# First stage: gate columns and denominator sums on ScalarE, the low part of value-key on GpSimd

**Trace summary.** One profiled execution on the slowest core, in us unless ns is written; L12 is line 12 of the kernel. 1 busy time (PEld: TensorE's weight loads), 2 busy tenths in 40 slices (PEclk: granted clock), 3 DMA queues, 4 the chain that ended last, 5 costly groups with the idle time before them and its releaser, 6 DMA issues.

```text
span 1860.1 us, 32932 instructions
## 1 busy us (share of the span) xinstructions
PE 1741.6 (94%) x11383; PEld 1562.7 (84%) x11383; DVE 1215.1 (65%) x2981; ACT 871.8 (47%) x1642; POOL 1010.6 (54%) x1395
## 2 busy tenths in 40 slices
PE   7999997599999998999999999998899999999994
PEld 7988896489999986898898888897788888888884
DVE  5788888644444465667767767778566756657664
ACT  4354543433333333556656656644344445444452
POOL 5367788531111044564676676635556666565664
PEclk9999998799999997999999999999899999999998
DMA  3212222332222156010222223101325234242340
GB/s 127 91 68 68 101 81 92 115 100 88 93 91 90 61 155 165 26 45 24 76 44 67 76 41 70 47 25 70 133 81 160 81 111 130 81 150 92 96 139 23
DMA packets 102629, 161.56 MB, mean 87 GB/s; under 512 B 14956, under 2 KB 74820, under 8 KB 101348
## 3 DMA queue, kind: packets, MB, share of 16 engines
q1 hardware_dynamic: 87028, 116.86, 19.5%
q0 software_dynamic: 15472, 43.05, 8.7%
HBM read 123.31 MB, written 36.55 MB: 86 GB/s over the span
## 4 chain that ended last, share of the span: by engine, by line
PE 54%; POOL 10%; DVE 6%; ACT 4%; issue 4%; DMA 1%; SPq 1%; POOLq 0%; DVEq 0%; ACTq 0%
PE c_ps L119 7%; PE c_ps L120 7%; PE c_ps L121 7%; PE b_ps L119 6%; PE b_ps L120 6%; PE b_ps L121 6%; PE c_ps L134 4%; PE c_ps L135 4%; PE c_ps L136 4%; POOL c_more_turned L1854 2%; POOL c_shared_place L1854 1%; PE c_ps L2384 1%; ACT c_shared_place L2053 1%; DVE c_neg_max L2201 1%; POOL c_shared_place L1862 1%
## 5 line engine op out<-in xcount | busy, mean ns | idle before, releaser
L1952 POOL TENSOR_TENSOR c_place<-c_shared_place,c_place 128x512 fp32r<-128x512 f32 x214 | 275.1, 1298 | 197.6 <-ACT c_place L2114 122.4
L1086 POOL DMA_INDIRECT b_xs<-x_rows,expert_tokens x56 | 57.3, 1023 | 194.4 <-PE b_ps L1277 174.4
L119 PE MATMUL c_ps<-c_place 128*128 128x264 f32 (+1 forms) x520 | 152.8, 294 | 6.0 <-DVE c_place L2154 3.6
L120 PE MATMUL c_ps<-c_place 128*128 128x264 f32 (+1 forms) x520 | 148.2, 285 | 0.0
L121 PE MATMUL c_ps<-c_place 128*128 128x264 f32 (+1 forms) x520 | 147.9, 284 | 0.0
L135 PE MATMUL c_ps<-c_downT_lo,c_place 128*128 128x256 f32 x512 | 143.5, 280 | 0.0
L134 PE MATMUL c_ps<-c_downT_hi,c_place 128*128 128x256 f32 x512 | 143.1, 279 | 0.1
L136 PE MATMUL c_ps<-c_downT_hi,c_place 128*128 128x256 f32 x512 | 143.1, 279 | 0.0
L2343 DVE SCALAR_TENSOR_TENSOR c_shared_place<-c_ps,c_shared_place 128x512 f32<-128x512 f32 x128 | 87.7, 686 | 78.9 <-ACT c_shared_place L2104 78.9
L2114 ACT ACTIVATE c_place<-c_shared_place 128x512 fp32r<-128x512 f32 x86 | 54.0, 630 | 157.9 <-DVE c_shared_place L2356 157.9
L119 PE MATMUL b_ps<-b_wout_hi,b_hT_hi 128*128 128x256 f32 x448 | 127.2, 284 | 0.0
(11 more groups left out here) (552 smaller groups left out, 6111.2 us busy)
## 6 DMA issues: line engine op xcount, KB each, us to landing
c_turned<-score_rows SPq DMA_DIRECT2D x7, 1280.0 KB, 6.7
b_win_raw<-xT SPq DMA_DIRECT2D x8, 1024.0 KB, 6.5
a_x_rows<-x SPq DMA_DIRECT2D x8, 1024.0 KB, 5.4
x_rows<-a_x SPq DMA_DIRECT2D x8, 1024.0 KB, 4.5
b_win_raw<-w_in SPq DMA_DIRECT2D x7, 1024.0 KB, 5.3
b_wout_raw<-w_out SPq DMA_DIRECT2D x7, 1024.0 KB, 5.8
c_turned<-score_rows SPq DMA_DIRECT2D x9, 768.0 KB, 4.7
expert_results<-b_results SPq DMA_DIRECT2D x13, 512.0 KB
```

Of the source, the lines that this page charges most:

```text
L119: pe.matmul(out, lh, rh, start=(j == 0), stop=False)
L120: pe.matmul(out, lh, rl, start=False, stop=False)
L1086: pool.indirect_dma_start(xs[:, t, :], None, d["x1"], bass.IndirectOffsetOnAxis(ap=inv[:, e * TILES + t:e * TILES + t + 1], axis=0), bound ...
L1952: pool.tensor_tensor(hid_lo[:, at, :], square[:, n % RING, :], f32(hid_hi[:, at, :]), ALU.subtract).then_inc(hid_split, 1)
```

**Timings so far.**

| | before |
|---|---|
| time, median of 3 runs | 1870.33 us (1868.12 to 1870.88) |
| the profiled execution, time / span | 1861.84 us / 1860.1 us |
| TensorE (PE) busy | 1741.6 us (94%) |
| VectorE (DVE) busy | 1215.1 us (65%) |
| ScalarE (ACT) busy | 871.8 us (47%) |
| GpSimd (POOL) busy | 1010.6 us (54%) |
| gate copies (L762), denominator sums (L789), 60 to 330 us | 48 of 161 ns, 28 of 220 ns |
| 178.5 to 216 us, one batch of the first stage: PE / DVE / ACT / POOL busy | 35.26 / 32.34 / 18.47 / 30.92 us |

**Reference program.**

```python
x = L0_attn_x                                   # (8, 1024, 256) float32
# first layer, 32 heads of width 8
qkv = relu(einsum('bnc,oc->bno', x, qkv_weight))
v_pad = concatenate([v, ones], axis=-1)
vk = einsum('bnhe,bnhd->bhed', v_pad, k)
vk_q = einsum('bhed,bnhd->bnhe', vk, q)
proj_input = vk_q[..., :D] / (vk_q[..., D:] + 1e-15)
y = einsum('bnc,oc->bno', proj_input, proj_weight) + proj_bias
x = layernorm(x + y)
# second layer: softmax over x @ router_w.T + router_b, the top two of 8 experts,
# 7 experts of 256 -> 1024 -> 256 with a capacity of 1024 rows, layernorm
x = layernorm(x + moe(x))
x = layernorm(x + attention(x))                 # third layer, 256 wide
x = layernorm(x + shared_and_routed_experts(x)) # fourth layer
```

**Patch.** The copies of the gate columns out of PSUM go from VectorE to ScalarE, ahead of the high part of the same tile. The sum of denominator and epsilon goes from VectorE to ScalarE, which writes one of two buffers. The low part of value-key goes from VectorE's `vk_lo` unit to GpSimd, behind the marks of the batch, and for the first batch behind the second split of x and the issue of the zero fill. In the last batch's list both `norm` units move behind the last `nd`.

```diff
--- before.py
+++ after.py
@@ -208,7 +208,7 @@
     PIECES = 4
     START = [("kv", t) for t in range(TILES)] + [("q", 0), ("q", 1), ("vk", 0), ("vk", 1), ("q", 2), ("vk_lo", 0), ("q", 3), ("fold", 0), ("split", 0)]
     assert sorted(START) == sorted([unit for unit in ORDER if unit[0] in NEXT] + [("fold", 0)])
-    LAST = [("nd", 0), ("gate", 0), ("norm", 0), ("nd", 1), ("norm", 1), ("nd", 2), ("nd", 3), ("scaled", 0),
+    LAST = [("nd", 0), ("gate", 0), ("nd", 1), ("nd", 2), ("nd", 3), ("norm", 0), ("norm", 1), ("scaled", 0),
             ("mixT", 0), ("mixT", 1), ("proj", 0), ("proj", 1), ("ids", 0), ("proj", 2), ("proj", 3), ("route", 0), ("inv", 0), ("slots", 0)]
     TAIL = [("scaled", 0), ("route", 0), ("norm", 0), ("norm", 1), ("ids", 0), ("slots", 0), ("inv", 0)]
 
@@ -221,7 +221,7 @@
     PROLOGUE, EACH = fills(START), fills(ORDER)
     FIRST = EACH - sum(COUNT.get(kind, 0) for kind, _ in ORDER if kind in LATE)
     assert EACH % BANKS == 0
-    CONSTS = 41
+    CONSTS = 42
     PAIRS, PLACES, SHARED_LANES = 2 * TILES, REAL * TILES, 4
     SCALED, ROUTE_STEPS = 2, 1 + TOP_STEPS + 2
     GATE_STEPS = 7
@@ -299,7 +299,7 @@
         vk_m, vk_by_lo = sb("vk_m", [P, CH, WIDE]), sb("vk_by_lo", [P, CH, P])
         vk_hi, vk_lo = pair("vk", [P, CH, WIDE])
         q_hi, q_lo = pair("q", [P, CH, SEQ])
-        den, rden = sb("den", [P, NDT, CH, BESIDE_V]), sb("rden", [P, NDT, CH, BESIDE_V])
+        den, rden, tiny = sb("den", [P, 2, NDT, CH, BESIDE_V]), sb("rden", [P, NDT, CH, BESIDE_V]), sb("tiny", [P, 1])
         mix_hi, mix_lo = pair("mix", [P, CH, SEQ])
         rows_wide, x1 = sb("rows", [P, TILES, WITH_GATE]), sb("x1", [P, TILES, C])
         rows = rows_wide[:, :, 0:C]
@@ -335,7 +335,7 @@
         bank_full, bank_free = sem("bank_full"), sem("bank_free")
         hi_done, vk_hi_done, vk_split = sem("hi_done"), sem("vk_hi_done"), sem("vk_split")
         vk_masked = sem("vk_masked")
-        den_chain, stats_done = sem("den_chain"), sem("stats_done")
+        den_done, den_chain, stats_done = sem("den_done"), sem("den_chain"), sem("stats_done")
         x_biased, x1_done, x1_stored = sem("x_biased"), sem("x1_done"), sem("x1_stored")
         logit_done, exp_done = sem("logit_done"), sem("exp_done")
         pool_chain, route_chain, gate_chain, slot_chain = sem("pool_chain"), sem("route_chain"), sem("gate_chain"), sem("slot_chain")
@@ -465,6 +465,7 @@
             pool.memset(in_lane[:], 0.0).then_inc(marked, 1)
             pool.memset(found[:], 0.0).then_inc(inv_added, 1)
             const(pool.memset(eights[:], float(TILES)))
+            const(pool.memset(tiny[:], ATTN_EPS))
             for j, value in enumerate(POOL_CONSTS):
                 const(pool.memset(pool_const[:, j, :], value))
             pool.memset(in_column[:], 0.0).then_inc(columns_marked, 1)
@@ -473,7 +474,7 @@
             const(pool.iota(first_ids[:, 0:1], pattern=[[0, 1]], base=0, channel_multiplier=1))
             const(pool.iota(first_ids[:, 1:1 + TILES], pattern=[[1, TILES]], base=-TILES, channel_multiplier=0))
             const(pool.iota(slots[:].rearrange("p a t -> p (a t)").bitcast(I32)[:, 0:EXPERTS], pattern=[[CAP, EXPERTS]], base=-TRASH, channel_multiplier=0))
-            pool.wait_ge(consts, 10 + EXPERTS + 18)
+            pool.wait_ge(consts, 10 + EXPERTS + 19)
             const(pool.tensor_copy(row_at[:], first_ids[:, 0:1]))
             const(pool.tensor_copy(tile_at[:], first_ids[:, 1:1 + TILES]))
             const(pool.tensor_copy(counting[:], first_ids[:, 1 + 2 * TILES:]))
@@ -535,20 +536,29 @@
             def mark_second(pairs=range(PAIRS)):
                 mark_lanes(pool, in_lane, place, pairs).then_inc(marked, 1)
 
+            def vk_low(b):
+                for p in range(CH):
+                    pool.wait_ge(vk_hi_done, CH * b + p + 1)
+                    pool.tensor_tensor(vk_lo[:, p, :], vk_m[:, p, :], f32(vk_hi[:, p, :]), ALU.subtract).then_inc(vk_split, 1)
+
             split_xT(0)
             bias(0)
             split_xT(1)
             unwritten = d["ys"][TRASH - CAP:TRASH + P, :].rearrange("(t p) c -> p t c", p=P)
             pool.dma_start(unwritten, zeros[:].unsqueeze(1).to_broadcast([P, CAP // P + 1, C])).then_inc(zero_filled, 16)
+            vk_low(0)
+            vk_low(1)
             split_xT(2)
             scale_rows(0)
             bias(1)
+            vk_low(2)
             with pool.Fori(1, BATCHES - 2) as i:
                 split_xT(i + 2)
                 scale_rows(i)
                 bias(i + 1)
                 mark_first(i - 1)
                 mark_second()
+                vk_low(i + 2)
             scale_rows(BATCHES - 2)
             mark_first(BATCHES - 3)
             bias(BATCHES - 1)
@@ -573,8 +583,20 @@
 
                 for unit in order(i):
                     kind, j = unit
-                    if kind == "kv":
+                    if kind == "nd":
+
+                        bank = bank_of(i, unit)
+                        parts = [(0, NDT)] if bank + NDT <= BANKS else [(g, g + 1) for g in range(NDT)]
+                        act.wait_ge(bank_full, number(i, unit) + NDT)
+                        wait_past(act, den_chain, TILES * i + NDT * j - NDT)
+                        for g, end in parts:
+                            sums = ps[:, (bank + g) % BANKS:(bank + g) % BANKS + end - g, 0:CH * WIDE].rearrange("p t (a n) -> p t a n", n=WIDE)[:, :, :, P:WIDE]
+                            act.activation(den[:, j % 2, g:end], sums, ACT.Identity, bias=tiny[:, 0:1]).then_inc(den_done, end - g)
+                    elif kind == "kv":
                         act.wait_ge(bank_full, number(i, unit) + COUNT["kv"])
+                        if j == 0 and not (isinstance(i, int) and i < 0):
+                            act.wait_ge(gate_summed, i + 1)
+                        act.activation(x_gate[:, j, :], ps[:, bank_of(i, unit), C:KEYS], ACT.Copy)
                         act.activation(kv_hi[:, j, :, 0:P].rearrange("p (a b) n -> p a b n", a=2), both_banks(i, unit), ACT.Relu).then_inc(hi_done, 1)
                     elif kind == "q":
                         copy_hi(unit, 0, q_hi[:, j % CH, bass.ts(j // CH, HALF)], ACT.Relu)
@@ -757,20 +779,14 @@
                     if kind == "kv":
                         hi_n[0] = hi_n[0] + 1
                         v.wait_ge(hi_done, hi_n[0])
-                        if j == 0 and not (isinstance(i, int) and i < 0):
-                            v.wait_ge(gate_summed, i + 1)
-                        v.tensor_copy(x_gate[:, j, :], ps[:, bank_of(i, unit), C:KEYS])
                         hi, lo = (part.rearrange("p (a b) n -> p a b n", a=2) for part in (kv_hi[:, j, :, 0:P], kv_lo[:, j, :, :]))
                         v.scalar_tensor_tensor(lo, both_banks(i, unit), 0.0, f32(hi), ALU.max, ALU.subtract).then_inc(bank_free, COUNT["kv"])
                     elif kind == "q":
                         at = (slice(None), j % CH, bass.ts(j // CH, HALF))
                         split_lo(unit, 0, q_hi[at], q_lo[at], True)
-                    elif kind == "vk_lo":
-                        for p in range(CH):
-                            v.wait_ge(vk_hi_done, CH * (i + 1) + p + 1)
-                            v.tensor_tensor(vk_lo[:, p, :], vk_m[:, p, :], f32(vk_hi[:, p, :]), ALU.subtract).then_inc(vk_split, 1)
                     elif kind == "vk":
                         v.wait_ge(bank_full, n + 1)
+                        wait_past(v, vk_split, CH * (i + 1))
                         bank = ps[:, bank_of(i, unit), :]
                         v.tensor_tensor(vk_m[:, j, :], bank[:, 0:WIDE], same_head[:], ALU.mult)
                         v.tensor_tensor(vk_by_lo[:, j, :], bank[:, WIDE:BOTH], same_head[:, 0:P], ALU.mult).then_inc(vk_masked, 1)
@@ -778,18 +794,11 @@
                         v.tensor_tensor(vk_m[:, j, 0:P], vk_m[:, j, 0:P], vk_by_lo[:, j, :], ALU.add).then_inc(bank_free, 1)
                     elif kind == "nd":
 
-                        before_nd = 2 * TILES * i + 2 * NDT * j
-                        bank = bank_of(i, unit)
-                        parts = [(0, NDT)] if bank + NDT <= BANKS else [(g, g + 1) for g in range(NDT)]
-                        v.wait_ge(bank_full, n + NDT)
+                        v.wait_ge(den_done, TILES * i + NDT * (j + 1))
                         if j:
                             v.wait_ge(bank_free, number(i, ("nd", j - 1)) + NDT)
-                        for g, end in parts:
-                            sums = ps[:, (bank + g) % BANKS:(bank + g) % BANKS + end - g, 0:CH * WIDE].rearrange("p t (a n) -> p t a n", n=WIDE)[:, :, :, P:WIDE]
-                            v.tensor_scalar(den[:, g:end], sums, ATTN_EPS, None, ALU.add).then_inc(den_chain, end - g)
-                        v.wait_ge(den_chain, before_nd + NDT)
-                        v.reciprocal(rden[:], den[:]).then_inc(den_chain, NDT)
-                        v.wait_ge(den_chain, before_nd + 2 * NDT)
```

(2 more changed lines are left out.)

**After the run.** The edit cost 1.2% of the run time.

The changed kernel takes 1888.06 us (1886.8 to 1895.74, 4 runs) against 1869.22 us (1866.88 to 1870.88, 4 runs) for the kernel before on the same chip: a ratio of 1.0118, 95% interval 1.0098 to 1.0137. It is slower by 1.2%, some 22 us by the ratio (18 to 26); the two medians lie 18.8 us apart.

The account below looks back on a forecast made before the run. The prediction took TensorE and VectorE to bound the first stage. It added 8 us at the start and 6 x 0.5 us for the batches, 11 us, to 1870.3 us: 1881 us, range 1870 to 1888.

Parts of the forecast that it names:

- The wait at the start: First batch: GpSimd's low part behind the x split and zero fill holds TensorE until about 43.0 us; 8 us, once.
- The wait for the old gate columns: Each batch: ScalarE's first gate copy waits for VectorE's read; third tile's low half slips from 193.4 to about 195.0.
- What the batches lose: First stage: the late third tile eats VectorE's saving, so each of six batches ends some 0.5 us later.
- VectorE's saved time: Per batch: gate copies 0.6 us, denominator sums 1.3, low part 0.52; 2.4 us, of which TensorE can regain at most 2.
- almost without a gap: First stage: VectorE runs on from batch to batch, and TensorE waits some 2 us per batch for it.
- The last batch: End of the first stage: the last batch waits for GpSimd's bias and gains nothing.

Follow-up runs that it names:

- the kernel with both edits: The changed kernel with the first batch's low part of value-key made ahead of the next x's split and old gate columns read first: 1864.69 us, ratio 0.9995.

**Why the prediction was wrong, and where it was right.**

The direction was right and the two places of the loss were named; the total was too small. 1881 us was forecast, with a range of 1870 to 1888, and 1888.06 us was measured, just outside. The main cause of the measured outcome is two waits of engines that work their lists in order: GpSimd's low part for the first batch stands behind 6 us of other work, and TensorE waits 8 us for it; and ScalarE's gate copy waits some 4.7 us per batch until VectorE has read the old gate columns, and holds the high parts and the norm behind it. With the low part made first and the old columns read as the first thing in a batch, and all the moved work left on the engines to which the change brought it, the ratio to the kernel before was 0.9995 (0.9979 to 1.0011) instead of 1.0118.

**The wait at the start: right.** The prediction said that TensorE would stand still until 43.0 us where it began at 34.88, for 8 us, since GpSimd's list puts the low part behind the split of the next x and the issue of the zero fill. TensorE began at 43.16 after 8.00 us without work. With the low part made first, the kernel took 1875.6 us, a ratio of 1.0045, which is 13.6 us less than the changed kernel by the ratios (7 to 20), and the first routing came 8.2 us sooner in its profile. The changed kernel's profile had lost 12.4 us by then. The other 4.2 us stayed with the low part made first; TensorE's clock was low for some 7 us in that profile too.

**The wait for the old gate columns: right.** It said that ScalarE would be held until VectorE had read them, that the norm would then stand ahead of the third tile, and that VectorE would get that tile about 1.6 us late. ScalarE was held for 4.62 us, and VectorE waited 0.80 us for the first tile, 1.77 us for the third and 0.59 us for the high half of mix. With the read as VectorE's first unit of the batch, and nothing else changed, the kernel took 1877.7 us, a ratio of 1.0061, and the mean batch fell from 40.31 to 38.16 us. ScalarE still waited 2.1 us per batch, without harm: with the copies back on VectorE, and so without that wait, the time was 1877.6 us.

**What the batches lose: the step that failed.** The prediction let VectorE's saved time, 2.4 us per batch, offset most of this and wrote "each of six batches ends some 0.5 us later", 3 us. The batches lost 2.6 us each, and 1.9 where the clock stayed up. The gate copies alone, moved in the kernel before, made it 12.9 us slower (ratio 1.0069, 1.0046 to 1.0093), 2.1 us for each of six batches. With 2.1 us in place of 0.5, and all else as predicted, the sum would have been 8 + 6 x 2.1 = 21 us, against the measured 22 by the ratio. There was no saving to offset the loss. The denominator sums on ScalarE and the low part on GpSimd alone, with the first low part made first, took 1.8 us per batch off VectorE by the prediction's count and gave a ratio of 0.9993 (0.9979 to 1.0008), with a batch of 38.07 us against 37.71 before. Nor did VectorE run almost without a gap, as the prediction had it: in the kernel before it waited 7.0 us in 11 waits over five batches for ScalarE's high parts, 1.4 us per batch. The profiles show three places where the saved time is used up; none was tested by itself:
- In the first half of a batch ScalarE's chain is the bound: norm, high parts, norm, high half of mix. With the sums and the low part alone moved, VectorE arrives earlier only to wait 0.95 us for the high half of mix, and the sum that ScalarE now makes ahead of the norm's second half delays that high half.
- In the changed kernel VectorE's second add of the two value-key parts runs beside GpSimd's first low part in each of the five batches, and takes 0.63 us instead of 0.29. The mean of these adds is 462 ns against 292 before, so two of them give back 0.34 us of the 0.52 that the low part had cost VectorE. With the sums and the low part alone moved, the two hardly meet (mean 332 ns, 0.08 us per batch), and still nothing is saved. The Trainium skill, page "SBUF — State Buffer", section "SBUF: two separate sides", says that VectorE with two inputs in SBUF and a GpSimd operation that reads SBUF want one shared pair of ports, and that the later one is held for the whole instruction of the other. The row agrees in kind and not in full: VectorE's add, begun at 194.08, 0.01 us behind GpSimd's operation of 0.49 us, took 0.34 us longer than alone and ended 0.15 us after it, where a hold to the end of that operation would have left its whole 0.29 us to do.
- Three of the four reciprocals of a batch come about as much sooner as the prediction had it, 0.3 us each (the first starts 0.55 us behind the routing's last cast where it was 0.90). The fourth waits 0.54 us for ScalarE's sum and comes 0.26 us later than before.

**The half clock: left out.** In two of the five batches of the changed kernel's profile the mean granted clock was 0.96 and the batch took 41.24 and 41.54 us where the other three took 39.38 to 39.90. In the second of them TensorE had just waited 2.17 us, and the next 3 us ran at 0.50. The windows of the two and of the one behind them:

```profile
145.90:187.10 41.20, 37.68 (x290) 35.40 (x290) 31.22 (x87) 19.86 (x52) 31.32 (x58) 0.96 0.22 77
187.10:228.70 41.60, 37.75 (x292) 35.46 (x292) 31.73 (x89) 19.86 (x52) 31.53 (x58) 0.96 0.22 76
228.70:268.60 39.90, 36.25 (x291) 33.96 (x291) 31.47 (x88) 19.88 (x52) 31.81 (x58) 1.00 0.23 79
```

Those two took 3.6 us more than two of the others (mean 39.58 us); the prediction had no term for it. With the low part made first, no batch of the profile lost its clock, and the mean batch was 39.76 us.

**The last batch: right.** It was to gain nothing. The routing of the seventh batch came 38.51 us behind that of the sixth, where it had been 38.46, and the last 11.63 us behind the seventh, where it had been 11.67. What the new place of the norm in the last batch's list does by itself wasn't tested.

**What to carry to other kernels.**

When an instruction moves to a less busy engine, its wait moves with it, and in that engine's order everything behind the wait is held: a copy of 0.18 us, made eight times per batch with one wait ahead of it, cost 2 us per batch, and moving one read of 0.2 us to the front of the batch took most of the loss away. An engine's idle time is no room for work whose place in the list lies behind other work: write down when the consumer starts and when the new producer reaches the instruction, above all in the first batch, where GpSimd was idle for 16 us and the low part was put behind the work that followed, though made first it ran at 30.00 and 31.92 us, before TensorE came for it. And before booking a saving on a nearly full engine, look for what it would wait for next; if another engine's result comes no sooner, as ScalarE's high half of mix did here, the saving can be worth nothing.

**What the runs showed that was not expected.**

TensorE's granted clock fell to 0.50 (1.2 GHz) near the start of the first value-key products without any standing still. Windows of three kernels: the low part made early, the kernel before with only the gate copies moved, and the sums and the low part alone with the first low part made first:

```profile
35.00:43.00 8.00, 8.00 (x43) 8.00 (x44) 3.13 (x11) 2.89 (x7) 6.18 (x5) 0.57 0.09 11
35.00:43.00 8.00, 8.00 (x45) 8.00 (x45) 3.76 (x14) 2.26 (x5) 6.00 (x5) 0.59 0.01 2
43.00:45.00 2.00, 2.00 (x11) 2.00 (x10) 1.27 (x4) 0.31 (x1) 2.00 (x2) 0.50 0.03 8
```

All three were busy all through; in the third the clock was low from about 41 to 47 us. Just ahead of these stretches TensorE ran 22 products of 8 columns. In the profile of the kernel before, and in that of the kernel with both edits, the same 22 products ran and the clock stayed at 1.00. The Trainium skill, page "TensorE: Matmul & The Clock Gate", section "What's actually happening", says that a monitor sets the clock by how busy TensorE has lately been; that fits the low clock behind the 8 us wait, while the busy column in these three kernels is full at 0.57, 0.59 and 0.50. Why one execution falls and the other doesn't stays open.

Waits of nearly one length had different ends. The batches of the changed kernel with waits of 1.73 and 1.74 us for the low half of mix kept the clock at 1.00, and the 2 us from 157 us on, behind a wait of 1.79 us, had 0.53.

Executions also differ at the start: in three of the eight profiles TensorE waited 2.3 to 3.1 us at about 20 us for VectorE's low parts, and in the others it didn't. It was through with the 8-column products at about 39.5 us in those three, and at 34.9 to 36.0 us in the others. The low clock for some 7 us is worth about 3.5 us more. That makes up to some 8 us between two executions of the same first stage, by an estimate from these figures, and it is why the totals in this text rest on the timed runs.
